# A new order of statements on five engines, from the first projection of a gated cross-attention block to its first block products

**Profiler page.** The page is one execution under the profiler, slowest core; times in us unless marked ns, Lnnn a source line. Parts: engine busy times, 40 slices in busy tenths (PEclk is TensorE's granted clock), DMA queues, the critical chain, the costliest instruction groups (busy, mean ns, idle before and its releaser), DMA issues.

```text
span 369.8 us, 5843 instructions
## 1 busy us (share of the span) xinstructions
PE 347.7 (94%) x2128; PEld 284.4 (77%) x2128; DVE 258.1 (70%) x464; ACT 223.7 (60%) x444; POOL 217.0 (59%) x186
## 2 busy tenths in 40 slices
PE   8796999899988898998999999999999999999996
PEld 6595978798776576775788888887888788888885
DVE  2874878999989778979668778775757953334234
ACT  2753388888979889999875685786124423332300
POOL 8520577799996998776297797799640021221200
PEclk9998999999999989999999999999999999999999
DMA  7989688743855044027030330300062021012114
GB/s 218 383 249 249 121 234 179 211 91 88 215 124 149 2 128 155 19 113 281 6 113 0 116 113 3 113 2 0 0 230 112 0 59 57 28 59 57 28 49 180
DMA packets 17916, 41.89 MB, mean 113 GB/s; under 512 B 2432, under 2 KB 7552, under 8 KB 15680
## 3 DMA queue, kind: packets, MB, share of 16 engines
q1 hardware_dynamic: 17312, 40.47, 36.3%
q10 hardware_dynamic: 576, 1.05, 0.8%
HBM read 30.76 MB, written 9.44 MB: 109 GB/s over the span
## 4 chain that ended last, share of the span: by engine, by line
PE 63%; DVE 11%; DMA 8%; SPq 5%; POOL 5%; ACT 5%; issue 3%; DVEq 0%
PE ps L2239 19%; PE ps L2241 18%; PE ps L2240 18%; DMA Qst<-qscr 2%; PE ps L2285 2%; DMA X<-in_x 2%; PE ps L2296 2%; DMA qscr<-QTL 2%; ACT E L920 1%; ACT PH L923 1%; SPq L293 1%; DVE Tf L1542 1%; POOL WL L603 1%; PE ps L2304 1%; DVE FL L1586 1%
## 5 line engine op out<-in xcount | busy, mean ns | idle before, releaser
L564 POOL TENSOR_TENSOR PL<-E,PH 128x512 f16<-128x512 f32 x64 | 74.9, 1192 | 8.7 <-ACT PH L923 5.1
L2239 PE MATMUL ps<-xH,WH 128*128 128x512 f32 x156 | 60.8, 390 | 0.2 <-POOL WL L603 0.2
L2241 PE MATMUL ps<-xH,WL 128*128 128x512 f32 x156 | 60.7, 389 | 0.0
L2240 PE MATMUL ps<-xL,WH 128*128 128x512 f32 x156 | 60.7, 389 | 0.0
L611 POOL TENSOR_TENSOR w2L_f<-w2L_f,gsc 128x512 f32<-128x512 f32 x14 | 15.1, 1088 | 68.8 <-DMA w2L_f<-in_w 68.8
L2239 PE MATMUL ps<-w2H,hH 128*128 128x512 f32 x112 | 43.8, 391 | 0.4 <-DVE h_f L1595 0.3
L1487 DVE TENSOR_REDUCE MX<-ps 128x8 f32<-128x1024 f32 x32 | 38.9, 1219 | 7.5 <-PE ps L2285 7.3
L2240 PE MATMUL ps<-w2L,hH 128*128 128x512 f32 x112 | 43.6, 389 | 0.0
L2241 PE MATMUL ps<-w2H,h 128*128 128x512 f32 x112 | 43.6, 389 | 0.0
L920 ACT ACTIVATE E<-ps 128x512 f32<-128x512 f32 x64 | 38.0, 607 | 6.9 <-PE ps L2296 6.9
L954 ACT ACTIVATE TA<-ps,hm 128x512 f32<-128x512 f32 x28 | 19.1, 683 | 35.3 <-DVE ps L1638 15.5
(11 more groups left out here) (150 smaller groups left out, 863.9 us busy)
## 6 DMA issues: line engine op xcount, KB each, us to landing
X<-in_w SPq DMA_DIRECT2D x7, 1024.0 KB, 4.8
Qst<-qscr SPq DMA_DIRECT2D x21, 256.0 KB, 4.5
w2L_f<-in_w SPq DMA_DIRECT2D x14, 256.0 KB, 2.6
FL_f<-in_w SPq DMA_DIRECT2D x5, 512.0 KB, 5.9
ct<-in_ctxt SPq DMA_DIRECT2D x8, 256.0 KB, 4.5
X<-in_x SPq DMA_DIRECT2D x8, 256.0 KB, 5.2
xscr<-X SPq DMA_DIRECT2D x2, 1024.0 KB, 4.8
X<-xscr SPq DMA_DIRECT2D x2, 1024.0 KB, 7.1
```

What stands on the lines that cost most here:

```text
L564: pool.tensor_tensor(PL[:, g % NL, :], E[:, g % NE, :], PH[:, g, :], ALU.subtract).then_inc(pL_ok, 1)
L2239: pe.matmul(out_ap, aH, bH, start=start, stop=False, skip_group_check=resumed)
L2240: pe.matmul(out_ap, aH, bL, start=False, stop=False, skip_group_check=resumed)
L2241: return pe.matmul(out_ap, aL, bH, start=False, stop=stop, skip_group_check=resumed)
```

**Timings so far.**

| what | value |
|---|---|
| time before, median of 3 (lowest, highest) | 372.35 us (370.61, 373.42) |
| the profiled execution's own time | 371.82 us |
| its span | 369.8 us |
| PE busy | 347.7 us, 94% |
| DVE busy | 258.1 us, 70% |
| ACT busy | 223.7 us, 60% |
| POOL busy | 217.0 us, 59% |
| share of PE in the chain that ended last | 63% |

**Task.**

```python
x = x + tanh(g_xattn[0]) * xattn(_layernorm(x), ctx, ctx, Wq, bq, Wk, bk, Wv, bv, Wo, bo)
x = x + tanh(g_ffn[0]) * ffn(_layernorm(x), w1, w1_scale, w3, w3_scale, w2, w2_scale)
# xattn: Q = q @ Wq + bq; K, V likewise with 8 heads
#        w = softmax(Q K^T / 4); y = w V; return y @ Wo + bo
# ffn:   g = x @ w1.T; u = x @ w3.T; h = silu(g) * u; return h @ w2.T
```

**Change tried.** Statements change their places on all five engines, and waits are added to them. No operation is added or taken out, and tile shapes stay. The parts below are the sync engine up to the first queries, TensorE around the first scores, GpSimd's filler scaling and bias adding, and TensorE's mixing of the fillers. The rest of the diff is of the same kind.

```diff
-FILL_G1, FILL_G, FILL_U1, FILL_U = (1, 5, 6, 14, 17), (3, 12, 9, 16, 19), (2, 7, 8, 13, 18), (4, 10, 11, 15, 20)
+FILL_G1, FILL_G, FILL_U1, FILL_U = (1, 5, 7, 13, 17), (3, 11, 8, 16, 19), (2, 9, 6, 12, 18), (4, 14, 10, 15, 20)
 # sync engine
             sp.wait_ge(qT_L, 2)
             queries_out(sp, 0, 1, 0, 2, ql_outa)
-            keys_out(sp, 1, 0)
-            context_in(sp, 6)
+            sp.wait_ge(kh_out, 32)
+            keys_in(sp, 1, 2, 1)
+            keys_out(sp, 1, 1)
+            keys_in(sp, 0, 0, 0)
+            keys_in(sp, 0, 2, 1)
             keys_in(sp, 0, 2, 0)
-            keys_in(sp, 0, 1, 0)
             sp.wait_ge(qT_H, 3)
             queries_out(sp, 0, 0, 2, 4, qh_out)
+            context_in(sp, 6)
             sp.wait_ge(qh_outa, 16)
             queries_part(sp, 0, 1, 0, 2, q_in1a)
+            keys_in(sp, 0, 1, 0)
             sp.wait_ge(ql_outa, 16)
             queries_part(sp, 0, 2, 0, 2, q_in1a)
-            keys_out(sp, 1, 1)
+            queries_part(sp, 0, 0, 0, 2, q_in1a)
             sp.wait_ge(qT_L, 4)
             queries_out(sp, 0, 1, 2, 4, ql_out)
-            queries_part(sp, 0, 0, 0, 2, q_in1a)
...
 # TensorE, the first scores
             project_q(W2, 0, 0, 2)
-            project_q(W2, 0, 2, 4).then_inc(q_ps, 1)
             pe.wait_ge(k_in0, 96)
             pe.wait_ge(q_in1a, 48)
             scores(0, 0)
+            project_q(W2, 0, 2, 4).then_inc(q_ps, 1)
+            scores(0, 1)
             pe.wait_ge(kT_L, 3)
             project_q(W1, 1, 0, 2)
             project_q(W1, 1, 2, 4).then_inc(q_ps, 1)
-            scores(0, 1)
...
 # GpSimd
             pool.wait_ge(PH_ok, 26)
+            pool.wait_ge(pv_ps, 22)
             weight_low(1)
+            scale_filler(0)
             pool.wait_ge(PH_ok, 27)
...
             pool.wait_ge(pv_ps, 25)
             weight_low(4)
-            add_out_bias(4)
             pool.wait_ge(E_ok, 30)
...
             pool.wait_ge(PH_ok, 34)
+            pool.wait_ge(pv_ps, 30)
+            pool.wait_ge(E_ok, 34)
+            pool.wait_ge(pL_ok, 30)
             weight_low(1)
-            scale_filler(0)
+            root2(1)
...
+            pool.wait_ge(pv_ps, 33)
+            weight_low(4)
             pool.wait_ge(mH_ok, 7)
             max_low(0, 4)
-            weight_low(2)
-            pool.wait_ge(E_ok, 36)
-            weight_low(3)
-            root2(1)
-            pool.wait_ge(E_ok, 37)
-            weight_low(4)
+            add_out_bias(4)
...
 # TensorE, the fillers
             scores_t(6, 7)
+            pe.wait_ge(x2L_ok, 4)
+            pe.wait_ge(fL_ok, 1)
+            filler(0, 0, 0)
+            project(W0, DM, aTH, aTL, O0, 1)
...
-            filler(0, 0, 1)
...
+            filler(0, 0, 1)
+            project(W0, DM, aTH, aTL, O0, 3, True).then_inc(o_ps, 1)
```

More of the change, by code:

```diff
@@ L358, in _ @@
             keys_out(sp, 0, 1)
+            context_in(sp, 5)
+            sp.wait_ge(kT_H, 1)
+            keys_out(sp, 0, 0)
             out_weights_in(sp)
+            sp.wait_ge(k_ps, 1)
+            context_in(sp, 4)
+            tokens_in(sp, 5)
+            sp.wait_ge(kT_H, 2)
+            keys_out(sp, 1, 0)
+            tokens_in(sp, 6)
             sp.wait_ge(kl_out, 16)
+            sp.wait_ge(kz_ok_pool, 1)
             keys_in(sp, 0, 1, 1)
-            context_in(sp, 5)
             sp.wait_ge(kh_out, 16)
+            sp.wait_ge(kz_ok_pool, 1)
             keys_in(sp, 0, 0, 1)
[L365 to L368, removed]
             sp.wait_ge(qT_H_dve, 1)
@@ L630, in _ @@
             root(5)
+            weights_low(WoH, WoL, O0, PW, woL_ok)
+            pool.wait_ge(mH_ok, 2)
+            max_low(2, 4)
+            max_low(0, 2)
+            pool.wait_ge(PH_ok, 1)
+            pool.wait_ge(E_ok, 1)
+            weight_low(0)
+            pool.wait_ge(E_ok, 2)
+            pool.wait_ge(PH_ok, 2)
+            weight_low(1)
             pool.wait_ge(mean1, 7)
@@ L663, in _ @@
             pool.wait_ge(E_ok, 10)
+            pool.wait_ge(PH_ok, 10)
             weight_low(1)
             pool.wait_ge(E_ok, 11)
+            pool.wait_ge(PH_ok, 11)
+            pool.wait_ge(pv_ps, 7)
+            pool.wait_ge(pL_ok, 7)
             weight_low(2)
+            pool.wait_ge(PH_ok, 12)
+            pool.wait_ge(pv_ps, 8)
+            pool.wait_ge(E_ok, 12)
+            pool.wait_ge(pL_ok, 8)
+            weight_low(3)
             pool.wait_ge(mH_ok, 4)
             max_low(0, 4)
-            weight_low(3)
             pool.wait_ge(E_ok, 13)
+            pool.wait_ge(PH_ok, 13)
             weight_low(4)
+            pool.wait_ge(mean1, 8)
+            epsilon(7)
+            pool.wait_ge(ve1_ok_pool, 2)
+            root(7)
             pool.wait_ge(PH_ok, 14)
             weight_low(5)
+            pool.wait_ge(bo_ok, 1)
+            add_out_bias(0)
+            add_out_bias(1)
             pool.wait_ge(E_ok, 15)
             pool.wait_ge(pv_ps, 11)
+            pool.wait_ge(PH_ok, 15)
             weight_low(6)
-            pool.wait_ge(bo_ok, 1)
-            add_out_bias(0)
             pool.wait_ge(PH_ok, 16)
+            pool.wait_ge(E_ok, 16)
+            pool.wait_ge(pv_ps, 12)
             weight_low(7)
             pool.wait_ge(PH_ok, 17)
+            pool.wait_ge(pv_ps, 13)
             weight_low(0)
+            add_out_bias(2)
+            pool.wait_ge(mH_ok, 5)
+            max_low(0, 4)
             pool.wait_ge(E_ok, 18)
+            pool.wait_ge(PH_ok, 18)
             weight_low(1)
@@ L1074, in _ @@
             max_rows(W0, 0, 4)
+            exp_full(5)
             exp_half(5)
-            exp_full(5)
+            act.wait_ge(qh_out, 32)
+            act.wait_ge(ql_out, 32)
+            act.wait_ge(q_ps, 10)
+            q_high(W1, 1)
+            act.wait_ge(st_ps, 7)
+            exp_full(6)
+            act.wait_ge(st_ps, 7)
+            exp_half(6)
+            act.wait_ge(q_ps, 11)
+            q_high(W2, 2)
+            act.wait_ge(E_ok, 4)
+            act.wait_ge(st_ps, 8)
+            exp_full(7)
+            act.wait_ge(st_ps, 8)
+            exp_half(7)
+            act.wait_ge(st_ps, 9)
+            exp_full(0)
+            act.wait_ge(r1_ok, 4)
+            v_second(6, W0)
+            exp_half(0)
+            act.wait_ge(st_ps, 10)
+            exp_full(1)
+            act.wait_ge(q_ps, 12)
+            q_high(W1, 3)
+            act.wait_ge(st_ps, 10)
+            exp_half(1)
+            act.wait_ge(st_ps, 11)
+            act.wait_ge(pL_ok, 7)
+            exp_full(2)
+            act.wait_ge(st_ps, 11)
+            exp_half(2)
+            act.wait_ge(st_ps, 12)
+            exp_full(3)
             act.wait_ge(nb1_ok, 7)
             normalise(6)
-            act.wait_ge(st_ps, 7)
-            exp_half(6)
-            exp_full(6)
-            gates()
-            act.wait_ge(qh_out, 32)
-            act.wait_ge(ql_out, 32)
-            q_high(W1, 1)
-            act.wait_ge(st_ps, 8)
-            exp_half(7)
-            exp_full(7)
-            act.wait_ge(st_ps, 9)
-            exp_full(0)
-            exp_half(0)
-            q_high(W2, 2)
-            act.wait_ge(st_ps, 10)
-            exp_half(1)
-            exp_full(1)
-            act.wait_ge(st_ps, 11)
-            exp_half(2)
-            exp_full(2)
-            v_second(6, W0)
-            act.wait_ge(st_ps, 12)
-            exp_full(3)
             exp_half(3)
+            act.wait_ge(pL_ok, 9)
+            act.wait_ge(st_ps, 13)
+            exp_full(4)
             act.wait_ge(st_ps, 13)
             exp_half(4)
-            q_high(W1, 3)
             act.wait_ge(aT_ps, 1)
             o_high(W2)
-            exp_full(4)
             act.wait_ge(pL_ok, 10)
@@ L1111, in _ @@
             exp_full(5)
-            exp_half(5)
             act.wait_ge(mT_ps, 4)
             max_rows(W0, 0, 4)
+            exp_half(5)
+            exp_full(6)
             exp_half(6)
-            exp_full(6)
+            act.wait_ge(st_ps, 16)
+            exp_half(7)
+            x_high(6, W1)
+            act.wait_ge(rs1_ok, 8)
+            act.wait_ge(nb1_ok, 8)
             normalise(7)
@@ L1225, in _ @@
             exp_half(7)
+            act.wait_ge(nb2_ok, 2)
+            normalise2(1)
+            filler_high(0)
+            act.wait_ge(st_ps, 41)
+            exp_half(0)
             act.wait_ge(pL_ok, 37)
@@ L1312, in _ @@
             filler_snap(0, 0)
+            act.wait_ge(pL_ok, 53)
+            act.wait_ge(st_ps, 57)
+            exp_full(0)
+            act.wait_ge(st_ps, 57)
+            exp_half(0)
+            act.wait_ge(st_ps, 58)
+            exp_half(1)
             act.wait_ge(st_ps, 58)
@@ L1717, in _ @@
             q_low(W2, 2)
+            statistics(4)
+            statistics(5)
             dve.wait_ge(qT_H, 3)
@@ L1739, in _ @@
             k_high(W1)
+            dve.wait_ge(xTH_ok, 4)
+            x_low(3, W2)
+            dve.wait_ge(rs1_ok, 5)
+            shift(4)
+            dve.wait_ge(v1_ok_act, 3)
```

(298 more changed lines are left out.)

1139 lines of the change are left out of this document (578 added, 561 removed).

**Predicted.** TensorE, nearly full, was taken as the bound: only its 15.2 us of idle time and reduced-clock stretches could change. The terms +2 - 3 - 1 - 2 + 1 = -3 us gave 369.4 us, range 362.5 to 377.0 us.

**Effect.** Slower: a run takes 3.5% more time than it did.

The changed kernel took 385.0 us (median of four runs, 383.62 to 385.6) against 372.88 us for the old one in the same comparison. The ratio is 1.0353, with a 95% interval of 1.0317 to 1.0389: 12 us slower. The forecast was 369.4 us.

The account below looks back on a forecast made before the run.

Parts of the forecast that it names:

- +2 us at the first scores: The 3.24 us gap before the first scores, ended by the load of the queries: a loss of about 2 us.
- one more transfer issued: Sync engine, between first query stores and last query load: eleven transfers instead of ten, 0.5 us more.
- a swap of statements: Before the first scores: twelve matmuls of 256 columns now come behind the wait, 1.4 us.
- -5 us behind it: The terms after the first scores: -3 near 125 us, -1 fillers, -2 short waits, +1 added waits.
- 15.2 us that TensorE stood idle: TensorE from 15 to 185 us: a new order wins or loses only there and in reduced-clock stretches.
- -3 near 125 us: Gap at 125 to 130 us, GpSimd scaling and bias adding moved: 1.8 us idle and about 1 us clock won.
- -1 among the fillers: From 160 to 178 us, TensorE idle 2.6 us: the new places of the fillers should win 1 us.
- -2 in short waits: The remaining 7.6 us of idle time in short waits: a guessed quarter falls away, 2 us.
- +1 for added ones: Added waits, most of them met long before: they give back 1 us.
- 1 us of clock won near 125 us: At 125 to 130 us, granted clock 0.86: about 1 us of clock counted as won.
- The strongest way to a slower kernel: First-scores gap grows past 5 us and displaced exponentials or differences return as TensorE waits: about 377 us.

Follow-up runs that it names:

- second comparison: The changed kernel run once more, unaltered, against the old kernel: 386.38 us, ratio 1.0360.

**Why the prediction was wrong.**

The changed kernel took 385.0 us against 372.88; the forecast was 369.4, 3 us faster. The main cause is that the new order makes TensorE wait 7.9 us longer in all (idle 22.1 us before, 30.0 after), and that behind these short waits its clock falls to half, which stretches the same matmuls by 6.2 us (busy 347.7 before, 353.9 after).

Two words for what follows: the front is the new order ahead of the first scores, the body is the new order from them on. Of the forecast's +2 us at the first scores, 0.5 us, one more transfer issued, belongs to the front, and the rest, 1.5 us for a swap of statements, to the body. With the -5 us behind it the body was booked at -3.5 us. Each half was measured with the other in the old order: the front cost 3.7 us and the body 4.4 us. The whole cost 12.1 us, 14.7 in a second comparison, so at least 4 us are lost only when both halves are there; in the profiles nearly all of that excess is busy time (6.3 of 7.2 us), which is clock. The step that failed most is thus the gain booked for the body, about 8 us off and of the wrong sign. The others are a path in the front that was not looked at, and the clock, for which no loss was booked. Behind all three stands one premise of the forecast: that a new order can win or lose only in the 15.2 us that TensorE stood idle between 15 and 185 us, and in its slow stretches. They limit what can be won, not what can be lost.

- **The body was put at -3.5 us and measured +4.4.** The forecast was +1.5 for the swap, -3 near 125 us, -1 among the fillers, -2 in short waits and +1 for added ones. The swap put twelve projection matmuls behind the first scores and their wait for the queries. It came out near its price: with the old front and the new body the first scores start 0.6 us earlier (32.73 against 33.32 us) and the fourth group of scores 1.1 us later (40.31 against 39.20). The gap near 125 us was read rightly: in the old kernel GpSimd ended one wait of TensorE there, of 0.64 us, and a wait of VectorE (0.70 us) just ahead of the other, of 1.04 us. In the changed kernel GpSimd ends no wait of TensorE there, but the idle time did not go: 3.4 us of 15 (125 to 140 us) after, 2.4 of 15 (115 to 130 us) before. VectorE ends 1.5 us of these waits now, ScalarE 0.9 and the load of the queries 0.9. In short waits nothing was won either: with the old front and the new body TensorE stood idle for 10.7 us from 62 to 142 us, against 6.2 in the old kernel. And there is a new gap, before a transposition of maxima whose bank still holds the transposed input of the feed-forward layer, which VectorE reads late. TensorE's timeline of the changed kernel, and of the kernel with the old front:

```profile
146.92 0.40 PE L2408 MATMUL ps<-identr,Mtok 128*16 128x128 f32 x4 [2.18 <-DVE xL L1660]
```

```profile
136.89 0.40 PE L2399 MATMUL ps<-identr,Mtok 128*16 128x128 f32 x4 [2.18 <-DVE xL L1656]
```

  The same 2.18 us stand in both, so this wait comes from the order of the body.
- **The front lost time on a path that was not looked at.** In the changed kernel the first scores came 7.4 us late (33.32 to 40.67 us), and there was no wait for the queries left before them, though the forecast saw the loss only in that wait. The delay was made earlier. TensorE took the value projection of sequences 2 and 3 ahead of the second half of the first key projection and waited 2.11 us for a context that the keys don't need. With them came late the bank that the first transposes use. ScalarE put the values' second part behind the first transposes, which held the second ones 1.94 us. The statement of TensorE, moved alone in the old kernel, cost 2.2 us; all moves of the front together cost 3.7 us (375.46 against 371.80).
- **The clock was counted as a gain only.** The forecast booked 1 us of clock won near 125 us and none lost behind new waits. In the changed kernel the granted clock was 0.87, 0.87 and 0.83 in the first three stretches of 20 us, against 1.00, 0.91 and 1.00 before. The changed kernel with 37 blank matmuls in seven of its gaps kept a clock of 1.00 there and took 381.3 us against 386.4 for the changed kernel beside it.
- **What held.** GpSimd's scaling of the first filler did move forward, and the stretch of the fillers lost less: its waits were 0.81 and 1.33 us after, 2.1 us in all, and 2.6 us before (1.02, 0.71 and 0.88). That is 0.5 us of the 1 us that was forecast, and far too little.
- **The strongest way to a slower kernel** was named as a gap of over 5 us before the first scores together with displaced work that returns as new waits, at 377 us. That gap did not grow; it was gone. The new waits came, and the body alone gives 376.2 us; that this is near 377 is in part luck, as the number was meant for both causes together.

GpSimd's timeline of the changed kernel, for the scaling and the bias adding that stood at 123.56 and 125.93 us before:

```profile
118.74 1.28 POOL L565 TENSOR_TENSOR X<-X,boT 128x512 f32<-128x512 f32 x1
122.23 1.89 POOL L579 TENSOR_TENSOR FL_f<-FL_f,nsc 128x1024 f32<-128x1024 f32 x1
```

The scaling starts 1.3 us earlier although the work around it is some 10 us late.

Shown by runs: the sizes of the two halves, and that filling gaps gives time back at a higher clock. Read from traces only: how the single waits share out the 4.4 us of the body, and ScalarE's part in the front. That what only both halves together lose is clock is read from one profile of each kernel and from the mean clocks of the runs. Not tried: undoing single statements of the body, and closing its gap at 144.7 us.

**What to carry to other kernels.**

Read the first stretch of a pipeline statement by statement even where its engines look idle: one operation that waits for a later input, set ahead of one whose result frees a bank, delays what is behind it. Before you book a gap as won, ask which engine's work will be waited for once the first one is out of the way; and take idle time as a limit on what can be won, not on what can be lost. When an order adds several short waits to TensorE, price them together with the clock behind them, and test halves of a reordering both ways; what doesn't add up points to something that the halves share, here the clock. Compare idle and busy time apart: the same matmuls with more busy time are a clock loss.

**What the runs showed of the hardware.**

Gaps of only 2 us were followed by half clock. In the changed kernel TensorE was idle for 2.11 us up to 11.27 us, and the next twelve matmuls of 256 columns took 4.51 us; with the new front and the old body the gap in the same place was 1.73 us and the same twelve took 2.83 us, at full clock. But the length of a gap does not settle it. The gap of 2.18 us before the transposed maxima was followed in one execution of the changed kernel by matmuls 0.43 us apart from 147.9 to 151.2 us, and with the old front by matmuls 0.23 us apart. In another execution of the changed kernel the same gap cost nothing:

```profile
149.62 0.40 PE L2408 MATMUL ps<-identr,Mtok 128*16 128x128 f32 x4 [2.18 <-DVE xL L1660]
```

The granted clock was 1.00 from 149 to 154 us there. In that same execution it was 0.50 from 130 to 135 us, behind 5 us with three waits of 0.6 us or less, where the first execution had 1.00. So the places of the half clock differ between executions of one kernel, and a gap of one length costs the clock in one and not in another. The Trainium skill, page "TensorE: Matmul & The Clock Gate", section "Part 1: The HAM clock gate (the 'warmup' mystery)", says that the low clock is the default and that activity releases it. The trace agrees: blank matmuls in the gaps kept the granted clock of the first 60 us at 1.00, where it was 0.89, 0.85 and 0.83 without them, and the kernel took 5.05 us less with them.
